# The shift row of an attention kernel, transposed on VectorE in blocks and carried by a DMA from SyncE

## The chip, the cores and the metric

The kernel runs on one core of a Trainium2 chip. The metric is the device time of one execution in microseconds (us), and of several runs the median. A core has TensorE for matmuls, VectorE (DVE), ScalarE (ACT), GpSimd (POOL) and SyncE (SP), which only issues DMAs here; each works through its own list of instructions, and the engines meet at semaphores.

## The reference, cut to what matters

```python
xn = _layernorm(x)                                  # x (4, 512, 128), fp32
xq = einsum('btd,hrd->bthr', xn, Q)                 # 16 heads, rank 64
xk = einsum('bud,hrd->buhr', xn, K)
scores = einsum('bthr,buhr->bthu', xq, xk) / sqrt(128)
attn = softmax(scores, axis=3)                      # over the 512 keys
a = einsum('bthu,bud,hde->bte', attn, xn, VO)
# top-1 gate over 8 experts with a capacity of 320 tokens each:
h = relu(einsum('ecm,emf->ecf', dispatched, w1) + b1[:, None, :])
expert_out = einsum('ecf,efm->ecm', h, w2) + b2[:, None, :]
out = x + a + combined                              # combined: expert rows times their gate
```

The softmax is computed as exp(score - row maximum). The kernel subtracts that maximum inside the score matmuls; the negated maximum of a query is called the shift here.

## The kernel before, in words

The 16 heads of 4 batches make 64 heads, numbered 0 to 63, in quads of four. Every engine runs a function `one(quad, k)` once for each head, a step; `Step(quad, k)` is the head whose scores run in it (`s`), and the same step also holds the row maxima of the next head (`s1`, k + 1), the values of the one before (`before`, k - 1), the output product of the one before that (`s2`, k - 2), and the projection to queries or keys of the head four further on (`a4`). Even `a4` makes the queries of two heads, odd `a4` their keys. Steps 0 to 3 are written out, and so are the four negative ones that fill the pipeline and two at the end that drain it; the steps between run in loops of one quad.

Queries and keys are split into a high and a low part, which together carry fp32's precision through faster matmuls. Four operands per head, in four buffers each, are laid out from these parts by SyncE's DMAs: `q_hh` (lines 335), `q_ml` (338), `k_hl` (342) and `k_1h` (345). Each is 128 rows by 512. Row 0 of `q_ml` holds the shift of the 512 queries and row 0 of `k_1h` ones, so that the second of the two matmuls of a score tile (line 1026) adds the shift.

The order of the work is the order in which the code is written; no scheduler moves it. In a step TensorE runs two maxima matmuls (line 1012: 128 queries against 512 keys, into one of the two banks `M[0]`, `M[1]`), four score matmuls (1025, 1026), eight of the output product (1069), the third maxima matmul, four score matmuls, the fourth maxima matmul, six value matmuls (1039 to 1041), two shift matmuls (1085), three of the projection (1100 to 1102) and six value matmuls. VectorE reduces each tile of maxima to one column (821). The two matmuls of line 1085 multiply two such columns each, `negmax`, by an identity `ident_r` and so turn them into rows 0 and 32 of `M[1]`; ScalarE copies row 0 into the first half of `q_ml`'s row (698), VectorE copies row 32 into the second (854). Line 1085 waits for the fourth maximum, the copies for line 1085, and the scores of the next step and the second maxima matmul for the copies.

ScalarE otherwise computes the exponentials twice (666 as fp32, 675 rounded to a high part), scales the output (659), copies the head output to `o_sb` (682) and makes the projection's high part (702). VectorE otherwise computes the exponentials' low part (830), two reciprocals (837), the sum into `acc` (859) and the projection's low part (865).

Beside the attention, the experts run between steps 11 and 12 (`EXPERTS_AT` is 3). Ahead of them GpSimd scatters the tokens to rows in HBM by expert (line 585, 16 indirect DMAs), which needs the rows zeroed first: the zero fill, line 428. SyncE issues the zero fill behind its share of step 0, two biases (431, 432) and the weights of the first experts (393, 396) behind its share of step 1, the first expert rows (401, 403) behind its share of step 9, and the projection weights of later heads (326) at the end of each of its steps.

The lines that decide when a score matmul may start, and where the shift goes, are:

```python
pe.wait_ge(q_ml_in[s.slot], (s.quad + 1) * 16)
pe.wait_ge(k_1h_in[s.slot], (s.quad + 1) * 16)
pe.wait_ge(shift_ok, s.n + 1)
pe.wait_ge(shift_rest_ok, s.n + 1)
scores(0)
```

Of the kernel before, what the change touches and what calls it, by code (L numbers as in the profile page):

```python
# [33 lines left out]
def attention_and_experts(nc, x, Q, K, VO, wg, w1, b1, w2, b2, out):  # L34
# [29 lines left out]
    with ctx:  # L64
# [33 lines left out]
        negmax = [sb(f"negmax{i}", [P, 2, 33], fp32r) for i in range(2)]  # L98
# [35 lines left out]
        ident_r = sb("ident_r", [P, P], fp32r)  # L134
# [9 lines left out]
        M = [bank("M0"), bank("M1")]  # L144
# [86 lines left out]
        shift_made = sem("shift_made")  # L231
        shift_ok = sem("shift_ok")
        shift_rest_ok = sem("shift_rest_ok")
# [63 lines left out]

        def laid_out(eng, quad, k, *sems):
# [13 lines left out]
        def _(sp):  # L312
# [33 lines left out]

            def one(quad, k):
                s, a3, a4, a6 = Step(quad, k), Step(quad, k + 3), Step(quad, k + 4), Step(quad, k + 6)
                if a4.real():
# [20 lines left out]
                    elif s.real():  # L370
# [6 lines left out]
                        lay_out_keys_again(a3, 0, a4)  # L377
                        lay_out_keys_again(a4, 1, a4)
# [45 lines left out]
            for k in range(-4, 1):  # L424
                one(0, k)

# [35 lines left out]
            for k in range(4):  # L462
                one(QUADS - 2, k)

# [10 lines left out]
        def _(pool):  # L475
# [20 lines left out]
            for i in range(2):  # L496
                pool.memset(negmax[i][:, :, :].bitcast(fp32), 0.0).then_inc(pad_ok, 1)
            pool.wait_ge(pad_ok, 10)
# [14 lines left out]
            def load_tokens(b):  # L513
                for half in range(2):
                    if b > 0 and half == 0:
                        pool.wait_ge(shift_made, b * H + 2)
                    elif b > 0:
                        pool.wait_ge(o_made, b * H)
# [99 lines left out]
        def _(act):  # L618
# [29 lines left out]
            def one(quad, k):  # L648
# [29 lines left out]
                if s2.real():  # L678
# [3 lines left out]
                    act.activation(o_sb[s2.par][:, :], values_bank(s2)[:, :], ACT.Copy).then_inc(o_ok, 1)  # L682
# [66 lines left out]
        def _(dve):  # L749
# [57 lines left out]
            dve.wait_ge(const_ok, 1)  # L807
            dve.tensor_copy(ident_r[:, :], ident[:, :]).then_inc(const_ok, 1)

            def one(quad, k):  # L810
# [3 lines left out]
                def maxima(tiles):  # L814
                    for j in tiles:
                        dve.wait_ge(m_made, s1.n * NT + j + 1)
                        if j == 0 and not s1.at_least(2):
                            dve.wait_ge(pad_ok, 10)
                        elif j == 0:
                            dve.wait_ge(shift_made, s1.n - 1)  # L820
                        dve.tensor_reduce(negmax[s1.par][:, j % 2, j // 2 * 32:j // 2 * 32 + 1], M[j % 2][:, :], AX.X, ALU.max,  # L821
                                          negate=True).then_inc(max_ok, 1)
# [17 lines left out]
                if s1.real():  # L840
                    maxima(range(0, 2))
# [3 lines left out]
                if s1.real():  # L845
                    maxima(range(2, NT))
                if s.real():
                    low_part(0)
                if s1.real():

                    dve.wait_ge(shift_made, s1.n + 1)
                    if not s1.at_least(4):
                        dve.wait_ge(pad_ok, 14)
                    dve.tensor_copy(q_ml[s1.slot][0:1, T // 2:T], M[1][32:33, 0:T // 2]).then_inc(shift_rest_ok, 1)
# [7 lines left out]
                if a4.real():  # L862
                    dve.wait_ge(hi_ok, a4.n + 1)
                    laid_out(dve, quad, k, (k_hl_in, 32) if k % 2 else (q_ml_in, 16))
                    dve.tensor_tensor(lo_part(a4), proj_bank(a4)[:, :], hi_part(a4).bitcast(fp32),
                                      ALU.subtract).then_inc(lo_ok, 1)
# [350 lines left out]
```

## Time and profile before

| what | value |
|---|---|
| time, median of 3 runs (lowest to highest) | 557.93 us (557.86 to 558.64) |
| the profiled execution, its own time | 558.25 us |
| its span; mean granted TensorE clock | 556.4 us; 0.984 |
| busy share of the span: TensorE, VectorE, ScalarE, GpSimd | 95%, 85%, 74%, 17% |
| moved by DMA; mean rate | 76.59 MB; 138 GB/s |

The profiled execution is one run of the program under the hardware profiler; its span runs from the first recorded instruction to the last, and what lies between the span and the time is start and end. All times in rows count from the span's start. A granted clock of 1.0 is TensorE at 2.4 GHz, 0.5 at 1.2 GHz. An engine's row that ends in "[0.78 <-PE SC L1026]" stood idle for 0.78 us ahead of it, until TensorE's line 1026 let it go. Matmuls are pipelined, so their printed durations overlap: what a matmul costs is the distance between starts.

### The profile page before, as it was taken

The page shows a single profiled execution, that of the slowest core. Times are in us where ns is not written, and L with a number is a line of the kernel's source. Part 1 is how long each engine was busy: PE and PEld are TensorE (multiplying, and loading weights), DVE is VectorE, ACT ScalarE, POOL GpSimd, SP SyncE. Part 2 cuts the span into 40 slices and gives each one's busy share as a digit, 9 for nine tenths or more (in the row PEclk, how much of TensorE's full clock was granted, in tenths as well). Part 3 has the DMA queues.
Part 4 walks back from the last instruction along what each step waited for, and adds up shares of the span by engine and source line. Part 5 has one row for each costly group of instructions (what it writes and reads, how often), then busy time and mean ns, then how long its engine had stood idle before and what let it go on. Part 6 is the DMA issues. An engine that isn't in the chain of part 4 may idle for free.

```text
span 556.4 us, 10988 instructions
## 1 busy us (share of the span) xinstructions
PE 529.7 (95%) x2761; PEld 438.3 (79%) x2761; DVE 473.7 (85%) x830; ACT 411.3 (74%) x746; POOL 95.2 (17%) x114
## 2 busy tenths in 40 slices
PE   3389999999999999999999999999999999999996
PEld 3277888878988888888888888888888888888884
DVE  6677999996647999999999999999999999999983
ACT  2556888882216888888888888888888888888885
POOL 6243873002214833000000020000000110000000
PEclk9688999999999999999999999999999999999999
DMA  9967865564554665555555565555555655555600
GB/s 247 202 172 193 201 167 142 127 146 109 150 151 120 170 176 123 132 132 132 132 120 122 121 158 120 122 132 132 132 129 120 163 122 123 121 122 132 155 17 19
DMA packets 63861, 76.59 MB, mean 138 GB/s; under 512 B 8896, under 2 KB 36576, under 8 KB 63840
## 3 DMA queue, kind: packets, MB, share of 16 engines
q1 hardware_dynamic: 59584, 70.05, 53.4%
q0 software_dynamic: 1664, 4.20, 2.4%
q10 hardware_dynamic: 2592, 2.10, 1.5%
q8 instruction: 9, 0.15, 0.1%
q14 instruction: 12, 0.10, 0.1%
HBM read 11.29 MB, written 4.72 MB: 29 GB/s over the span
## 4 chain that ended last, share of the span: by engine, by line
PE 92%; DVE 3%; DMA 2%; ACTq 1%; issue 1%; ACT 1%; SPq 0%
PE M L1012 11%; PE SC L1025 11%; PE OUT L1040 11%; PE OUT L1039 11%; PE SC L1026 10%; PE OUT L1041 10%; PE OUT L1069 10%; PE OUT L1100 3%; PE OUT L1101 3%; PE OUT L1102 3%; PE OUT L1166 2%; PE M L1166 2%; PE M L1085 1%; DMA k_hl<-lo_made 1%; PE SC L1155 1%; PE SC L1157 1%
## 5 line engine op out<-in xcount | busy, mean ns | idle before, releaser
L821 DVE TENSOR_REDUCE negmax<-M 128x1 fp32r<-128x512 f32 x256 | 170.2, 685 | 37.4 <-PE M L1012 33.8
L666 ACT ACTIVATE probs<-SC 128x1024 f32<-128x1024 f32 x128 | 133.5, 1043 | 69.8 <-PE SC L1026 69.8
L830 DVE TENSOR_TENSOR p_lo<-probs,p_hi 128x1024 fp32r<-128x1024 f32 x128 | 155.2, 1213 | 2.0 <-ACT p_hi L675 1.9
L675 ACT ACTIVATE p_hi<-SC 128x1024 fp32r<-128x1024 f32 x128 | 134.1, 1048 | 0.0
L1012 PE MATMUL M<-k_hl,q_hh 128*128 128x512 f32 x256 | 98.3, 426 | 9.4 <-DMA k_hl<-lo_made 7.6
L1025 PE MATMUL SC<-q_hh,k_hl 128*128 128x512 f32 x256 | 101.6, 397 | 0.0
L1026 PE MATMUL SC<-q_ml,k_1h 128*128 128x512 f32 x256 | 101.3, 396 | 0.0
L1040 PE MATMUL OUT<-p_hi,xa_cur 128*128 128x512 f32 x252 | 100.1, 397 | 0.0
L1039 PE MATMUL OUT<-p_hi,xa_cur 128*128 128x512 f32 x252 | 99.7, 396 | 0.0
L1041 PE MATMUL OUT<-p_lo,xa_cur 128*128 128x512 f32 x252 | 99.4, 394 | 0.0
L659 ACT ACTIVATE y_sb<-OUT,rden 128x128 f32<-128x128 f32 x256 | 80.5, 375 | 2.7 <-DVE rden L837 2.5
L1069 PEld LDWEIGHTS OUT<-VOp,o_sb 128*128 128x128 f32 x512 | 66.9, 191 | 6.4 <-ACT o_sb L682 1.1
L1069 PE MATMUL OUT<-VOp,o_sb 128*128 (+1 forms) x512 | 67.5, 275 | 0.7 <-ACT o_sb L682 0.7
L1012 PEld LDWEIGHTS M<-k_hl,q_hh 128*128 128x128 f32 x256 | 48.6, 192 | 20.3 <-issue 8.1
L1026 PEld LDWEIGHTS SC<-q_ml,k_1h 128*128 128x128 f32 x256 | 48.6, 190 | 11.2
L1039 PEld LDWEIGHTS OUT<-p_hi,xa_cur 128*128 128x128 f32 x252 | 47.6, 189 | 11.6 <-issue 0.3
L1041 PEld LDWEIGHTS OUT<-p_lo,xa_cur 128*128 128x128 f32 x252 | 47.5, 188 | 11.3
L1025 PEld LDWEIGHTS SC<-q_hh,k_hl 128*128 128x128 f32 x256 | 48.9, 191 | 9.1 <-issue 0.6
L1040 PEld LDWEIGHTS OUT<-p_hi,xa_cur 128*128 128x128 f32 x252 | 47.4, 188 | 10.7
L682 ACT ACTIVATE o_sb<-OUT 128x512 f32<-128x512 f32 x63 | 37.8, 600 | 24.0 <-PE OUT L1041 23.8
L520 POOL DMA_DIRECT2D xa_cur<-xa x8 | 6.1, 757 | 226.0 <-PE M L1085 217.8
L859 DVE TENSOR_TENSOR acc<-acc,y_sb 128x512 f32 (+1 forms) x64 | 42.9, 671 | 1.5 <-ACT y_sb L659 1.5
(169 smaller groups left out, 590.0 us busy)
## 6 DMA issues: line engine op xcount, KB each, us to landing
q_hh<-hi_made SPq DMA_DIRECT2D x124, 128.0 KB, 2.3
k_hl<-hi_made SPq DMA_DIRECT2D x62, 128.0 KB, 2.2
k_hl<-lo_made SPq DMA_DIRECT2D x62, 128.0 KB, 2.4
q_ml<-lo_made SPq DMA_DIRECT2D x62, 128.0 KB, 2.4
k_1h<-hi_made SPq DMA_DIRECT2D x62, 128.0 KB, 2.4
w_cur<-W SPq DMA_DIRECT2D x60, 128.0 KB, 2.0
w_cur<-in_L_ffn_w SPq DMA_DIRECT2D x16, 256.0 KB, 3.0
xa_cur<-xa POOLq DMA_DIRECT2D x8, 256.0 KB, 2.6
```

The source lines that it names most:

```text
L659: last = act.activation(y_sb[:, n, :], OUT[half][:, c:c + D], ACT.Copy, scale=rden[:, n:n + 1])
L666: act.activation(probs[half][:, :], SC[half][:, :], ACT.Exp, scale=SCALE)
L675: act.activation(p_hi[s.par][:, half * 2:half * 2 + 2, :].rearrange("p n t -> p (n t)"), SC[half][:, :], ACT.Exp, scale=SCALE).then_inc(p_ ...
L821: dve.tensor_reduce(negmax[s1.par][:, j % 2, j // 2 * 32:j // 2 * 32 + 1], M[j % 2][:, :], AX.X, ALU.max, negate=True).then_inc(max_ok, 1)
L830: dve.tensor_tensor(lo, probs[half][:, :], hi.bitcast(fp32), ALU.subtract).then_inc(p_lo_ok, 1)
L1012: pe.matmul(M[j % 2][:, :], q_hh[s1.slot][:, j * P:(j + 1) * P], k_hl[s1.slot][:, :], start=True, stop=True).then_inc(m_made, 1)
L1025: pe.matmul(o, k_hl[s.slot][:, key], q_hh[s.slot][:, :], start=True, stop=False)
L1026: last = pe.matmul(o, k_1h[s.slot][:, key], q_ml[s.slot][:, :], start=False, stop=True)
L1039: pe.matmul(o, xa_cur[:, 0, u, :], p_hi[before.par][:, u, :], start=u == 0, stop=False)
L1040: pe.matmul(o, xa_cur[:, 1, u, :], p_hi[before.par][:, u, :], start=False, stop=False)
L1041: last = pe.matmul(o, xa_cur[:, 0, u, :], p_lo[before.par][:, u, :], start=False, stop=u == NT - 1)
L1069: last = pe.matmul(OUT[n // 2][:, c:c + D + 1], o_sb[s2.par][:, n * P:(n + 1) * P], VOp[:, bass.ds(s2.h, 1), :].rearrange("d o e -> d (o e ...
```

## The change

The matmuls of line 1085, their identity `ident_r` and both copies into `q_ml` are gone. `negmax` is now one tile of 128 by 128, and the maximum of query tile j goes to column 32 j. Behind the fourth maximum VectorE transposes that tile in blocks of 32 by 32 into `shift_rows`: block (g, j) is transposed in place, so that row 32 g holds the shift of queries 32 g to 32 g + 31 of all four tiles. One DMA takes these four rows, 512 bytes each, to row 0 of `q_ml`. The row's queries are then in the order (g, j, i), no longer (j, g, i). So the low queries that fill the rest of `q_ml` are written in that order (VectorE, `from_natural`), the score matmul with `q_hh` reads the queries in that order, and ScalarE turns the head's output back into the natural order when it copies it to `o_sb`.

SyncE issues the DMA at the start of step k, for the head of step k + 1, and waits there for the transpose; for the first four heads ScalarE issues it. The third and fourth maxima matmul now stand together ahead of the second half of the scores. SyncE issues the two `k_1h` DMAs of an odd step one step later, behind the shift. The zero fill, the two biases and the two second expert weights move behind SyncE's share of step 3, the first weight one place up. GpSimd's reload of tokens waits for half of the values where it waited for line 1085, and SyncE runs the four steps of the last quad too.

The diff, cut to its core:

```diff
-        negmax = [sb(f"negmax{i}", [P, 2, 33], fp32r) for i in range(2)]
+        negmax = sb("negmax", [P, P])
+        shift_rows = sb("shift_rows", [P, P])
...
+        def from_natural(ap):
+            return ap.rearrange("p (j g i) -> p g j i", j=NT, g=4)
+        def from_blocked(ap):
+            return ap.rearrange("p (g j i) -> p g j i", j=NT, g=4)
...
+            def lay_out_shift(s):
+                sp.wait_ge(row_ok, s.n + 1)
+                sp.dma_start(q_ml[s.slot][0:1, :].rearrange("o (g i) -> o g i", g=NT).bitcast(fp32),
+                             shift_rows[0:P:32, :]).then_inc(shift_in[s.par], 16)
             def one(quad, k):
                 s, a3, a4, a6 = Step(quad, k), Step(quad, k + 3), Step(quad, k + 4), Step(quad, k + 6)
+                s1 = Step(quad, k + 1)
+                if s1.real() and not (isinstance(s1.n, int) and s1.n < 4):
+                    lay_out_shift(s1)
+                if k % 2 == 0 and Step(quad, k - 1).real() and a3.real():
+                    lay_out_keys_again(Step(quad, k + 2), 0, a3)
+                    lay_out_keys_again(a3, 1, a3)
...
-                        lay_out_keys_again(a3, 0, a4)
-                        lay_out_keys_again(a4, 1, a4)
...
-            for k in range(-4, 1):
+            for k in range(-4, 2):
                 one(0, k)
-
+            load_w1(0)
+            sp.wait_ge(w_ok, 4)
+            for k in range(2, 4):
+                one(0, k)
             sp.wait_ge(const_step, 1)
             sp.dma_start(rows_in[0:SLOTS, :].rearrange("(p c) m -> p c m", p=P),
                          zeros[:, :].unsqueeze(1).to_broadcast([P, SLOTS // P, D])).then_inc(zero_ok, 16)
-            one(0, 1)
             sp.dma_start(b1_raw, b1.rearrange("e (n f) -> (e n) f", f=P)).then_inc(bias_in, 16)
             sp.dma_start(b2_sb[:, :, :], b2.rearrange("(o e) m -> o e m", o=1).to_broadcast([P, E, D])).then_inc(bias_in, 16)
-            load_w1(0)
             for q in range(2):
                 load_w2(q, q)
-            sp.wait_ge(w_ok, 4)
-            for k in range(2, 4):
-                one(0, k)
...
-                    act.activation(o_sb[s2.par][:, :], values_bank(s2)[:, :], ACT.Copy).then_inc(o_ok, 1)
+                    act.activation(from_natural(o_sb[s2.par][:, :]), from_blocked(values_bank(s2)[:, :]), ACT.Copy).then_inc(o_ok, 1)
...
-                if s1.real():
-                    act.wait_ge(shift_made, s1.n + 1)
-                    if not s1.at_least(4):
-                        act.wait_ge(pad_ok, 14)
-                    act.activation(q_ml[s1.slot][0:1, 0:T // 2], M[1][0:1, 0:T // 2], ACT.Copy).then_inc(shift_ok, 1)
+                if isinstance(s1.n, int) and 0 <= s1.n < 4:
+                    act.wait_ge(row_ok, s1.n + 1)
+                    act.dma_start(q_ml[s1.slot][0:1, :].rearrange("o (g i) -> o g i", g=NT).bitcast(fp32),
+                                  shift_rows[0:P:32, :]).then_inc(shift_in[s1.par], 16)
...
+                    dve.wait_ge(max_ok, s1.n * NT + NT)
+                    if s.real():
+                        dve.wait_ge(shift_in[s.par], (s.quad * 2 + s.slot // 2 + 1) * 16)
+                    if not s1.at_least(4):
+                        dve.wait_ge(pad_ok, 13)
+                    dve.transpose(shift_rows[:, :], negmax[:, :]).then_inc(row_ok, 1)
...
-                    dve.tensor_copy(q_ml[s1.slot][0:1, T // 2:T], M[1][32:33, 0:T // 2]).then_inc(shift_rest_ok, 1)
...
-                        pe.matmul(o, k_hl[s.slot][:, key], q_hh[s.slot][:, :], start=True, stop=False)
+                        pe.matmul(o, k_hl[s.slot][:, key], from_natural(q_hh[s.slot][:, :]), start=True, stop=False)
...
-                    pe.wait_ge(shift_ok, s.n + 1)
-                    pe.wait_ge(shift_rest_ok, s.n + 1)
+                    pe.wait_ge(shift_in[s.par], (s.quad * 2 + s.slot // 2 + 1) * 16)
                     scores(0)
...
                 if s1.real():
-                    maxima(range(2, 3))
+                    maxima(1)
                 if s.real():
                     scores(1)
-                if s1.real():
-                    maxima(range(3, NT))
                 if before.real() and s.real():
                     values(0)
-                if s1.real():
-
-                    pe.wait_ge(max_ok, s1.n * NT + NT)
-                    for i in range(2):
-                        last = pe.matmul(M[1][0:33, i * P:(i + 1) * P], negmax[s1.par][:, i, :], ident_r[:, :], start=True, stop=True)
-                    last.then_inc(shift_made, 1)
```

Three places show what moves. The first is TensorE's order within a step, from the second half of the scores to the projection; `M` is the bank of maxima, `SC` that of scores, `OUT` that of values and projection. Before:

```order
L1025 MATMUL SC<-q_hh,k_hl 128x512
L1026 MATMUL SC<-q_ml,k_1h 128x512
L1012 MATMUL M<-k_hl,q_hh 128x512
L1039 MATMUL OUT<-p_hi,xa_cur 128x512
L1040 MATMUL OUT<-p_hi,xa_cur 128x512
L1041 MATMUL OUT<-p_lo,xa_cur 128x512
L1039 MATMUL OUT<-p_hi,xa_cur 128x512
L1040 MATMUL OUT<-p_hi,xa_cur 128x512
L1041 MATMUL OUT<-p_lo,xa_cur 128x512
L1085 MATMUL M<-ident_r,negmax 33x128 x2
L1100 MATMUL OUT<-xp,w_cur 128x512
```

Changed, from the two maxima matmuls on:

```order
L1022 MATMUL M<-k_hl,q_hh 128x512 x2
L1035 MATMUL SC<-q_hh,k_hl 128x512
L1036 MATMUL SC<-q_ml,k_1h 128x512
L1035 MATMUL SC<-q_hh,k_hl 128x512
L1036 MATMUL SC<-q_ml,k_1h 128x512
L1049 MATMUL OUT<-p_hi,xa_cur 128x512
L1050 MATMUL OUT<-p_hi,xa_cur 128x512
L1051 MATMUL OUT<-p_lo,xa_cur 128x512
L1049 MATMUL OUT<-p_hi,xa_cur 128x512
L1050 MATMUL OUT<-p_hi,xa_cur 128x512
L1051 MATMUL OUT<-p_lo,xa_cur 128x512
L1100 MATMUL OUT<-xp,w_cur 128x512
```

The fourth maxima matmul moved from behind the scores to ahead of them, next to the third, and the two matmuls of line 1085 are gone from between the values and the projection.

The second place is SyncE's order around the zero fill (`expert_rows_in<-eo`), in the steps that are written out; `w_cur<-W` are the projection weights of a later head. Before:

```order
L326 DMA w_cur<-W 128x256
L428 DMA expert_rows_in<-eo 2560x1x128
L335 DMA q_hh<-hi_made 64x512 x2
L338 DMA q_ml<-lo_made 64x512
L342 DMA k_hl<-hi_made 64x512
L342 DMA k_hl<-lo_made 64x512
L342 DMA k_hl<-hi_made 64x512
L342 DMA k_hl<-lo_made 64x512
L345 DMA k_1h<-hi_made 64x512 x2
L326 DMA w_cur<-W 128x256
L431 DMA eo<-in_L_ffn_b 32x128
L432 DMA b_sb<-in_L_ffn_b 128x1024
```

Changed, from the end of step 3's share on (the branch is the entry into the loop over quads):

```order
L351 DMA k_hl<-lo_made 64x512
L335 DMA w_cur<-W 128x256
L449 DMA expert_rows_in<-eo 2560x1x128
L451 DMA eo<-in_L_ffn_b 32x128
L452 DMA b_sb<-in_L_ffn_b 128x1024
L414 DMA w_cur<-in_L_ffn_w 128x4x128 x2
L455 UNCONDITIONAL_BRANCH
L358 DMA q_ml<-shift_rows 1x4x128
L354 DMA k_1h<-hi_made 64x512 x2
L344 DMA q_hh<-hi_made 64x512 x2
```

The zero fill, the biases and the two second weights moved from the shares of steps 0 and 1 to the end of that of step 3, and the first DMA behind them is the shift row of head 5.

The third place is SyncE's order ahead of the experts, where the first expert rows are loaded (`rows<-expert_rows_in`). Before:

```order
L345 DMA k_1h<-hi_made 64x512 x2
L326 DMA w_cur<-W 128x256
L401 DMA rows<-expert_rows_in 128x2x128
L403 DMA rows<-expert_rows_in 64x128
L401 DMA rows<-expert_rows_in 128x2x128
L403 DMA rows<-expert_rows_in 64x128
L393 DMA w_cur<-in_L_ffn_w 128x512
L335 DMA q_hh<-hi_made 64x512 x2
```

Changed:

```order
L335 DMA w_cur<-W 128x256
L419 DMA rows<-expert_rows_in 128x2x128
L421 DMA rows<-expert_rows_in 64x128
L419 DMA rows<-expert_rows_in 128x2x128
L421 DMA rows<-expert_rows_in 64x128
L411 DMA w_cur<-in_L_ffn_w 128x512
L358 DMA q_ml<-shift_rows 1x4x128
L354 DMA k_1h<-hi_made 64x512 x2
L344 DMA q_hh<-hi_made 64x512 x2
```

The two `k_1h` DMAs moved from ahead of the expert rows to behind them, and the shift row of head 11 now stands between.

## Rows read from the trace of the kernel before

**Rows 1.** The page, the chain that ended last, share of the span by engine

```profile
PE 92%; DVE 3%; DMA 2%; ACTq 1%; issue 1%; ACT 1%; SPq 0%
```

**Rows 2.** The timeline of TensorE within one step: start us, us, engine line op out<-in

```profile
301.39 0.39 PE L1026 MATMUL SC<-q_ml,k_1h 128*128 128x512 f32 x1
...
301.85 0.39 PE L1026 MATMUL SC<-q_ml,k_1h 128*128 128x512 f32 x1
...
305.75 0.28 PE L1085 MATMUL M<-ident_r,negmax 128*33 128x128 f32 x2
...
306.39 0.40 PE L1102 MATMUL OUT<-xp,w_cur 128*128 x1
```

**Rows 3.** The timeline of TensorE, first score matmul of steps 5 and 11

```profile
73.11 0.40 PE L1025 MATMUL SC<-q_hh,k_hl 128*128 128x512 f32 x1
...
117.03 0.40 PE L1025 MATMUL SC<-q_hh,k_hl 128*128 128x512 f32 x1
```

**Rows 4.** The list of TensorE's waits: us in total, times, longest us

```profile
PE M L1012 <- DMA k_hl<-lo_made: 7.6, 1, 7.6
...
PE M L1085 <- DVE negmax L821: 1.6, 2, 0.8
```

**Rows 5.** The timeline of ScalarE and VectorE in that step and behind it

```profile
306.08 1.08 ACT L675 ACTIVATE p_hi<-SC 128x1024 fp32r<-128x1024 f32 x1
...
307.35 1.21 DVE L830 TENSOR_TENSOR p_lo<-probs,p_hi 128x1024 fp32r<-128x1024 f32 x1
308.59 0.69 DVE L865 TENSOR_TENSOR lo_made<-OUT,hi_made 128x512 fp32r<-128x512 f32 x1
309.20 1.28 DVE L821 TENSOR_REDUCE negmax<-M 128x1 fp32r<-128x512 f32 x2
310.39 0.28 DVE L837 RECIPROCAL rden<-OUT 128x2 f32<-128x2 f32 x2
```

**Rows 6.** The timeline of step 0: a waiting maxima matmul's weights, the next matmul

```profile
32.53 0.19 PEld L1012 LDWEIGHTS M<-k_hl,q_hh 128*128 128x128 f32 x1 [1.26 <-DVE negmax L821]
...
32.87 0.40 PE L1025 MATMUL SC<-q_hh,k_hl 128*128 128x512 f32 x1
```

**Rows 7.** The timeline of SyncE's queue: start us, us of the issue

```profile
54.30 0.59 SPq L431 DMA_DIRECT2D eo<-in_L_ffn_b  x1
...
69.06 0.60 SPq L345 DMA_DIRECT2D k_1h<-hi_made  x1
...
70.34 0.60 SPq L326 DMA_DIRECT2D w_cur<-W  x1
...
117.23 0.59 SPq L393 DMA_DIRECT2D w_cur<-in_L_ffn_w  x1
```

**Rows 8.** DMA issues, single instances: count, KB, us from issue to landing

```profile
expert_rows_in<-eo SPq DMA_DIRECT2D x1, 1280.0 KB, 6.4
...
eo<-in_L_ffn_b SPq DMA_DIRECT2D x1, 16.0 KB, 1.9
...
q_ml<-lo_made SPq DMA_DIRECT2D x1, 128.0 KB, 4.9
...
w_cur<-in_L_ffn_w SPq DMA_DIRECT2D x1, 256.0 KB, 3.9
```

**Rows 9.** Line 396, the two second expert weights: duration ns, first and last start

```profile
L396 SPq DMA_DIRECT2D w_cur<-in_L_ffn_w x2: 434/470/507, 55.9 to 56.4; - x2
...
DMA to landing us min/median/max: 5.9/6.5/7.1
```

**Rows 10.** Busy time of PE, PEld, DVE, ACT, POOL; clock, DMA share, GB/s

```profile
23.00:29.40 6.40, 5.26 (x15) 3.33 (x16) 3.25 (x6) 1.87 (x6) 2.39 (x4) 0.50 0.79 172
```

**Rows 11.** The timeline of VectorE at the start

```profile
11.02 1.29 DVE L788 TENSOR_TENSOR W<-OUT,W 128x512 fp32r<-128x512 f32 x2 [1.22 <-ACT W L626]
...
14.49 0.23 DVE L808 CAST ident_r<-ident 128x128 fp32r<-128x128 f32 x1
```

**Rows 12.** The scatter of token rows: duration ns, first and last start us

```profile
L585 POOL DMA_INDIRECT expert_rows_in<-xn,idx_in x16: 963/974/1878, 63.0 to 85.5; - x16
```

More of the change, by code:

```diff
@@ L230, in attention_and_experts @@
         max_ok = sem("max_ok")
-        shift_made = sem("shift_made")
-        shift_ok = sem("shift_ok")
-        shift_rest_ok = sem("shift_rest_ok")
+        shift_in = [sem(f"shift_in{i}") for i in range(2)]
+        row_ok = sem("row_ok")
+        half_made = sem("half_made")
         scores_made = sem("scores_made")
@@ L463, in _ @@
                 one(QUADS - 2, k)
+            for k in range(4):
+                one(QUADS - 1, k)
             for b in range(B):
@@ L812, in one, with maxima @@
                 s2, s1, a4 = Step(quad, k - 2), Step(quad, k + 1), Step(quad, k + 4)
-                def maxima(tiles):
-                    for j in tiles:
+                def maxima(half):
+                    for j in range(half * 2, half * 2 + 2):
                         dve.wait_ge(m_made, s1.n * NT + j + 1)
-                        if j == 0 and not s1.at_least(2):
-                            dve.wait_ge(pad_ok, 10)
+                        if j == 0 and not s1.at_least(1):
+                            dve.wait_ge(pad_ok, 9)
                         elif j == 0:
-                            dve.wait_ge(shift_made, s1.n - 1)
-                        dve.tensor_reduce(negmax[s1.par][:, j % 2, j // 2 * 32:j // 2 * 32 + 1], M[j % 2][:, :], AX.X, ALU.max,
-                                          negate=True).then_inc(max_ok, 1)
+                            dve.wait_ge(row_ok, s1.n)
+                        dve.tensor_reduce(negmax[:, j * 32:j * 32 + 1], M[j % 2], AX.X, ALU.max, negate=True).then_inc(max_ok, 1)
                 def low_part(half):
@@ L840, in one @@
                 if s1.real():
-                    maxima(range(0, 2))
+                    maxima(0)
                 if s2.real():
@@ L994, in one, with maxima @@
                 a3, a4 = Step(quad, k + 3), Step(quad, k + 4)
-                def maxima(tiles):
-                    for j in tiles:
-                        if j == 0:
-                            pe.wait_ge(q_hh_in[s1.slot], (s1.quad + 1) * 32)
-                            pe.wait_ge(k_hl_in[s1.slot], (s1.quad + 1) * 32)
-                            if s.real():
-                                pe.wait_ge(max_ok, s.n * NT + NT - 1)
-                            else:
-                                pe.wait_ge(w_ok, 4)
-                        elif j == 1:
-                            if s1.at_least(1):
-                                pe.wait_ge(shift_ok, s1.n)
-                                pe.wait_ge(shift_rest_ok, s1.n)
-                        else:
+                def maxima(half):
+                    if half == 0:
+                        pe.wait_ge(q_hh_in[s1.slot], (s1.quad + 1) * 32)
+                        pe.wait_ge(k_hl_in[s1.slot], (s1.quad + 1) * 32)
+                        if not s.real():
+                            pe.wait_ge(w_ok, 4)
+                    for j in range(half * 2, half * 2 + 2):
+                        if s1.at_least(1) or j > 1:
                             pe.wait_ge(max_ok, s1.n * NT + j - 1)
-                        pe.matmul(M[j % 2][:, :], q_hh[s1.slot][:, j * P:(j + 1) * P], k_hl[s1.slot][:, :],
-                                  start=True, stop=True).then_inc(m_made, 1)
+                        pe.matmul(M[j % 2], q_hh[s1.slot][:, j * P:(j + 1) * P],
+                                  k_hl[s1.slot][:, :], start=True, stop=True).then_inc(m_made, 1)
                 def scores(half):
@@ L1041, in values @@
                         last = pe.matmul(o, xa_cur[:, 0, u, :], p_lo[before.par][:, u, :], start=False, stop=u == NT - 1)
-                    if half == 1:
-                        last.then_inc(o_made, 1)
+                    last.then_inc(o_made if half == 1 else half_made, 1)
                 if s1.real():
-                    maxima(range(0, 2))
+                    maxima(0)
                 if s.real():
```

31 lines of the change are left out of this document (12 added, 19 removed).

## The prediction, made before the changed kernel ran

> **What bounds the kernel now.** I read the page first: 92% of the chain of waits that ended last lies on TensorE [rows 1]. So a change is worth what it takes from TensorE's queue or makes that queue wait. Next came the timeline of one step (of the 64 heads, numbered 0 to 63). The reader is to see matmuls of 512 columns that start 0.23 us apart, with two exceptions: around the two shift matmuls of line 1085, from whose start to that of the last projection matmul 0.64 us pass [rows 2]. Between the first score matmuls of steps 5 and 11 lie 43.92 us, so a step takes 7.32 us [rows 3]. In the list of waits TensorE waits long only before step 0, 7.6 us for a layout of keys; in front of line 1085 it waits 1.6 us, in two instances at the start [rows 4]. Then I followed one step through ScalarE and VectorE [rows 5, 6], and last I read SyncE's issues and the landings of its DMAs, because the shift will now come through that queue [rows 7 to 9].
>
> **What goes from TensorE.** Without line 1085 the last projection matmul would start two pitches later, 0.47 us, where it now takes 0.64: 0.17 us a step, and the TensorE floor of a step is 7.15 us.
>
> **What takes part of it back.** The fourth maxima matmul moves up directly behind the third. It overwrites the bank of the second and so waits for the second maximum on VectorE. That closes a loop over two steps: scores, the step's exponentials and high parts on ScalarE, the low part and the projection's low part on VectorE, two maxima, the fourth maxima matmul, and on to the scores after next. From rows: from the last score matmul of the first half, 301.85, to the end of ScalarE's last high part of the step, 306.08 + 1.08, 5.31 [rows 2, 5]; a semaphore, some 0.05; from the low part to the projection's low part 1.24; to the first maximum 0.61; two maxima 1.28 [rows 5]; a semaphore 0.05. Together 8.54. A maxima matmul that waited for its maximum loads its weights at 32.53 and lets the next matmul start at 32.87, 0.34 [rows 6]. From there it is 4 score, 6 value, 3 projection, 6 value, 2 maxima and 3 score matmuls to the start of the loop, 24 pitches of 0.23 or 5.6. The loop is 14.5, a step 7.24. Rounding in a sum of so many terms is about 0.05, so I take 7.22, that is 0.10 us a step; bounds 0.05 (the matmul waits longer) and 0.17 (the loop closes under the floor). Steps 2 to 10 and 12 to 62 are 60: 6.0 us, between 3.0 and 10.2.
>
> The waits of 1.6 us in front of line 1085 go [rows 4], but in steps 0 and 1 the fourth maxima matmul now waits about 0.6 us longer than the third; I take 1.0, bounds 0 and 1.6. Gain in all: 7.0.
>
> **What is put on VectorE and ScalarE.** The transpose is not in the trace. Its bounds are a copy of the same 128x128 elements, 0.23, and an operation on 512 elements from PSUM, 0.69 [rows 11, 5]; I take the copy, since the size is the same. It replaces the copy of half a row, and the low part behind it waits for ScalarE anyway; even 0.69 costs nothing. The strided reading of the projection and of the head outputs: VectorE took 1.29 for two operations written in runs of 128, 0.65 each, against 0.69 in one run [rows 11, 5], so no surcharge; upper bound 0.05 on every second step, inside the 3.0 above. ScalarE loses an operation and has no stall of its own on the path.
>
> **The shift's way in a steady step.** First maximum at 309.20, two maxima 1.28, two more 1.28, the reciprocals of 0.28 between [rows 5], a transpose of 0.23: the row is ready at about 312.3. A small DMA, 16 KB, landed 1.9 us after its issue [rows 8], so 314.3. The scores that need it start at 301.16 + 2 x 7.32 = 315.8. About 1.5 us to spare (1.0 with the late bound of the transpose), hidden by the values and projection matmuls. If that cover is gone, see rival C. The two key DMAs that now stand behind the shift are needed two steps later and cost nothing.
>
> **The one place where it is not hidden: step 5.** SyncE issues the zero fill, the two biases and two expert weights directly behind step 3's share, and the shift row of step 5 only behind them. When: before, two key DMAs at 69.06 stood ahead of the head weights at 70.34 [rows 7]; they are moved, so the weights go out at 69.06 and the zero fill 0.64 later at 69.70. The zero fill landed 6.4 us after its issue: 76.1. The rest of the burst was in the queue once before: the first bias, issued at 54.30, landed at 56.2 (1.9), and the second of the two expert weights, issued at 56.4, at 63.5 (7.1) [rows 7 to 9]. That is 7.3 us for 1280 KB (by their shapes 512 for the second bias, 256 for the first weight, 2 x 256 for the second ones), and without the 256 KB that now go earlier four fifths, 5.8. So the burst ends at 81.9 and the shift row of 2 KB behind it at about 82.1. The first scores of step 5 started at 73.11 [rows 3]; both ends follow step 4, so an earlier start of the kernel moves them together. TensorE stands still for 9.0 us, and VectorE and ScalarE with it. Bounds: 1.5 if the queue does not hold the small DMA (SyncE's five issues alone end at about 72.5; landing 74.5), and 10 if the scatter of the token rows, which starts when the zero fill has landed, slows the burst.
>
> The Trainium skill (DMA: Bandwidth & Descriptors, section Queues, rings and completion order) says that each DMA engine takes the descriptors of one issuing engine's ring in order, yet that completion is not first-in first-out per issuing engine, as a DMA may use fewer than all sixteen. By the first half the row waits out the burst; by the second it could land early, which is rival B. The trace agrees with the first half, 5.9 and 7.1 us for two DMAs behind the burst [rows 9]; no run here shows a DMA on fewer engines yet.
>
> After such a stand the clock is at its lower level: TensorE had waited 7.6 us before step 0 [rows 4], and in the 6.40 us behind it the granted clock was 0.50, 1.2 GHz, with 5.26 busy [rows 10]. At half the clock a busy stretch of 5.2 us gives half the work, so I take 2.4; bounds 0 and 3.0.
>
> **Step 11.** The shift row of step 11 is issued behind the four loads of expert rows and the second expert weight. That weight went out at 117.23, landing after 3.9 [rows 7, 8]; without the two key DMAs (1.28) it goes out at 115.95 and lands at 119.9, the shift just behind at 120.0. The scores started at 117.03 [rows 3]: 3.0 us, bounds 1.7 (issue at 116.6, landing after 2.0) and 3.5.
>
> The later zero fill also delays the scatter on GpSimd, from 63.0 to 76.1; its sixteen operations took until 85.5 + 1 [rows 12], so it now ends near 100, and the loads that wait for it stand just ahead of the expert weight at 117.23 [rows 7]. Hidden. The first four rows go out from ScalarE's queue, which has no such burst ahead; nothing, at most 1 us in step 3.
>
> **The sum.** The profiled execution took 558.25 (span 556.4 and 1.85 around it). 558.25 - 7.0 + 9.0 + 2.4 + 3.0 = 565.65. The median of the runs is 557.93, 0.32 lower, so the forecast is 565.3 us. Its own range, all bounds of gain and waits taken together without the case that the queue lets the row pass: 560.0 to 570.5.
>
> **Rivals.** A is the forecast, chance 0.70; its far ends reach into no change and faster, 0.02 each.
>
> B, faster: the small DMA passes the burst. For it speaks that it is four runs of 512 bytes and may sit on few engines; against it that a 128 KB DMA behind the same burst took 4.9 us [rows 8]. Then step 5 costs 1.5, step 11 1.7, the clock does not fall: 557.93 - 7.0 + 3.2 = 554.1 (549.3 with the largest gain). Chance 0.15.
>
> C, much slower: the row is late in every step. It decides from a landing time of about 3.4 us on (1.9 plus 1.5 to spare). At the 4.9 of a DMA behind a burst each of 60 steps would lose 1.5, 90 us in all; at 3.9, as for step 11, 30 us: 595. Against it: in the steady state no such burst stands ahead. Chance 0.06.
>
> D, TensorE reads queries in runs of 32 elements more slowly: 256 score matmuls. No row shows it; if each took the pitch of the half clock, 0.2 us more, that is 51 us. For nothing at all speaks that VectorE's runs cost nothing. Chance 0.04.
>
> E, no change: gains at their upper bound, 10.2 + 1.6 = 11.8, against a burst that drains in two thirds of its time, 6 + 2.4 + 3 = 11.4. Chance 0.05.
>
> **How the numbers follow.** Faster: B and the low end of A, 0.17; within 0.2% (1.1 us, about what a measurement of this kernel can tell from no change): E and a piece of A, 0.07; slower: 0.76. The range of 8 in 10 reaches down into E and part of the way to B, 556.5, and up to A's own end, 570.5; B's centre, C and D stay out.
>
> **What would show it.** In the list of waits of the changed kernel, TensorE's score matmul waits for the DMA of q_ml from shift_rows once for 8 to 10 us near 72 and once for 2 to 3 near 125, with a half clock behind the first; the median landing of that DMA is about 2 us, its maximum about 10. The distance of first scores in the later steps is 7.15 to 7.27. The forecast is wrong if that maximum is below 4 us (B), if the wait stands in every step (C), or if score matmuls lie more than 0.23 apart (D).

## The result, and the profile after

The changed kernel took 568.49 us in the median of four runs (567.56 to 569.30), the kernel before 558.28 beside it: a ratio of 1.0177, 95% interval 1.0149 to 1.0206. The forecast was 565.3 us. The profiled executions have spans of 556.4 and 565.4 us, and the following is read from these two.

The chain of waits of the changed kernel, share of the span by engine, answers to [rows 1]:

```profile
PE 81%; ACT 4%; DVE 4%; DMA 3%; issue 3%; SPq 3%; ACTq 1%; DVEq 0%
```

TensorE's part of the chain fell from 92% to 81%. TensorE's list of waits (us in total, times, longest) says on whom it waits now, beside what it waited for before [rows 4]:

```profile
PE SC L1035 <- DMA q_ml<-shift_rows: 11.3, 2, 9.3
...
PE OUT L1077 <- DVE lo_made L882: 2.4, 1, 2.4
```

The two waits for the shift row are those that were forecast, 9.3 us before step 5 and 1.95 before step 11. The 2.4 us for VectorE's low part were not.

The start of the first score matmul of every step, in the two traces, gives the account. A minus is time won:

| stretch | before, us | after, us | difference | forecast |
|---|---|---|---|---|
| up to step 2 | 51.15 | 49.38 | -1.8 | -1.0 |
| 51 steps in which nothing special happens, each | 7.32 | 7.18 | -6.8 in all | -6.0 |
| step 3 to 4 | 7.34 | 10.38 | +3.0 | 0 |
| step 4 to 5 | 7.31 | 16.66 | +9.35 | +9.0 |
| step 5 to 6 | 7.32 | 8.64 | +1.3 | +2.4 |
| step 10 to 11 | 7.31 | 9.29 | +2.0 | +3.0 |
| step 11 to 12, with the experts | 52.38 | 53.88 | +1.5 | 0 |
| steps 34 to 35 and 50 to 51, both together | 14.62 | 15.88 | +1.25 | 0 |
| from the start of step 60 to the end | 35.63 | 34.79 | -0.8 | 0 |

The sum is +9.0, the difference of the spans.

SyncE's queue around step 5 (start us, us of the issue), which answers to [rows 7], and the first score matmul of that step:

```profile
70.62 0.63 SPq L449 DMA_DIRECT2D expert_rows_in<-eo  x1
71.31 2.86 SPq L451 DMA_DIRECT2D eo<-in_L_ffn_b  x1
74.21 1.21 SPq L452 DMA_DIRECT2D b_sb<-in_L_ffn_b  x1
75.47 1.10 SPq L414 DMA_DIRECT2D w_cur<-in_L_ffn_w  x2
76.70 0.59 SPq L358 DMA_DIRECT2D q_ml<-shift_rows  x1
...
83.61 0.79 PE L1035 MATMUL SC<-q_hh,k_hl 128*128 128x512 f32 x1 [9.31 <-DMA q_ml<-shift_rows]
```

The row was transposed by 70.96, went out at 76.70 and was there at 83.6. The forecast had the zero fill at 69.70 and the row there at 82.1. Nearly half of the delay passed before the row was issued at all: the issue behind the zero fill took 2.86 us, where others take 0.6.

The two stretches behind the waits (length, busy time of PE, PEld, DVE, ACT, POOL, granted clock, DMA share, GB/s) answer to [rows 10]:

```profile
83.61:87.61 4.00, 4.00 (x16) 3.48 (x17) 0.65 (x3) 1.81 (x4) 3.09 (x4) 0.64 0.76 205
...
130.28:134.90 4.62, 4.62 (x17) 4.07 (x18) 1.21 (x4) 2.93 (x6) 0.00 (x0) 0.63 0.60 142
```

A mean clock of 0.64 over 4.00 us is 2.9 us at 1.2 GHz and the rest at 2.4; at half speed those 2.9 us do the work of 1.45. Step 5 to 6 took 8.64 us where a step takes 7.18, 1.46 more. The clock also fell behind the wait of 1.95 us before step 11, to a mean of 0.63 over 4.62 us, 3.4 us at the lower level; step 11 to 12 took 1.5 us longer.

The wait that was not forecast is on VectorE and GpSimd. Their timelines at the end of step 2, first of the changed kernel, then of the kernel before:

```profile
55.34 4.52 DVE L843 TENSOR_TENSOR p_lo<-probs,p_hi 128x1024 fp32r<-128x1024 f32 x1 [0.34 <-ACT p_hi L692]
...
55.30 3.48 POOL L523 TENSOR_TENSOR xa<-xn,xa 128x1536 fp32r<-128x1536 f32 x1
```

```profile
55.28 1.18 POOL L578 TENSOR_TENSOR rows<-rows,spare 128x16 f32<-128x16 f32 x1
56.52 2.10 POOL L579 CAST idx_in<-rows 128x16 uint32<-128x16 f32 x1
58.58 3.50 POOL L506 TENSOR_TENSOR xa<-xn,xa 128x1536 fp32r<-128x1536 f32 x1
...
55.16 1.22 DVE L830 TENSOR_TENSOR p_lo<-probs,p_hi 128x1024 fp32r<-128x1024 f32 x1
...
57.35 1.21 DVE L830 TENSOR_TENSOR p_lo<-probs,p_hi 128x1024 fp32r<-128x1024 f32 x1
```

After the change VectorE waited 0.34 us for ScalarE ahead of its low part; in that gap GpSimd's subtraction began, 0.04 us earlier than the low part, and the low part ended 1.08 us after the subtraction: it stood still meanwhile. Before the change VectorE had no gap there. Two small operations of GpSimd, 0.22 and 0.20 us elsewhere, took 1.18 and 2.10 and ended within 0.1 us of VectorE's two low parts, and the subtraction ran under VectorE's reductions. TensorE meets the delay in step 3. The same shows at the end of step 33, where GpSimd adds the experts' rows to the output and a low part takes 2.01 us instead of 1.23, and 16 steps later.

### The profile page after: what moved, and what is told of

Its sections match the earlier page's. It is cut to its first block, busy times and chain, and to the rows that moved or that the text cites. A ratio compares the mean times of both kernels' runs of the same rounds, so it can differ in the third digit from the quotient of the medians.

```text
span 565.4 us, 10543 instructions
## 1 busy us (share of the span) xinstructions
PE 525.9 (93%) x2633; PEld 436.1 (77%) x2633; DVE 468.6 (83%) x829; ACT 398.9 (71%) x682; POOL 89.9 (16%) x113
## 4 chain that ended last, share of the span: by engine, by line
PE 81%; ACT 4%; DVE 4%; DMA 3%; issue 3%; SPq 3%; ACTq 1%; DVEq 0%
PE SC L1035 10%; PE M L1022 10%; PE SC L1036 10%; PE OUT L1049 9%; PE OUT L1051 9%; PE OUT L1050 9%; PE OUT L1077 9%; PE OUT L1101 2%; PE OUT L1102 2%; PE OUT L1100 2%; PE OUT L1166 2%; PE M L1166 2%; DMA q_ml<-shift_rows 2%; DVE negmax L835 1%; ACT p_hi L692 1%
## 5 line engine op out<-in xcount | busy, mean ns | idle before, releaser
L843 DVE TENSOR_TENSOR p_lo<-probs,p_hi 128x1024 fp32r<-128x1024 f32 x128 | 160.0, 1250 | 26.6 <-ACT p_hi L692 26.2
L835 DVE TENSOR_REDUCE negmax<-M 128x1 f32<-128x512 f32 x256 | 164.0, 682 | 7.3 <-PE M L1022 3.8
L1035 PE MATMUL SC<-q_hh,k_hl 128*128 128x512 f32 x256 | 103.0, 403 | 11.3 <-DMA q_ml<-shift_rows 11.3
L1022 PE MATMUL M<-k_hl,q_hh 128*128 128x512 f32 x256 | 89.4, 428 | 10.6 <-DMA k_hl<-lo_made 7.3
L1077 PEld LDWEIGHTS OUT<-VOp,o_sb 128*128 128x128 f32 x512 | 68.6, 194 | 9.9 <-DVE lo_made L882 2.9
L1077 PE MATMUL OUT<-VOp,o_sb 128*128 (+1 forms) x512 | 69.7, 279 | 3.1 <-DVE lo_made L882 2.4
```

The costliest lines, as they stand in the source:

```text
L835: dve.tensor_reduce(negmax[:, j * 32:j * 32 + 1], M[j % 2], AX.X, ALU.max, negate=True).then_inc(max_ok, 1)
L843: dve.tensor_tensor(lo, probs[half][:, :], hi.bitcast(fp32), ALU.subtract).then_inc(p_lo_ok, 1)
L1022: pe.matmul(M[j % 2], q_hh[s1.slot][:, j * P:(j + 1) * P], k_hl[s1.slot][:, :], start=True, stop=True).then_inc(m_made, 1)
L1035: pe.matmul(o, k_hl[s.slot][:, key], from_natural(q_hh[s.slot][:, :]), start=True, stop=False)
L1077: last = pe.matmul(OUT[n // 2][:, c:c + D + 1], o_sb[s2.par][:, n * P:(n + 1) * P], VOp[:, bass.ds(s2.h, 1), :].rearrange("d o e -> d (o e ...
```

## The experiments

Executions of one kernel with the change lie some 5 us apart (560.42 to 565.40 us in one of them), and part of that comes before the places that the edits touch: in the ten kernels with the change step 2 started anywhere between 46.7 and 50.3 us. So the readings rest on the steps in the traces. "Theory Q" is the forecast's: the row waits in SyncE's queue for the burst of the zero fill, the biases and the weights.

**The burst back in its old place.**

```diff
-            for k in range(-4, 2):
+            for k in range(-4, 1):
                 one(0, k)
+            # the zero fill
+            one(0, 1)
+            # both biases
             load_w1(0)
+            # both load_w2
             sp.wait_ge(w_ok, 4)
             for k in range(2, 4):
                 one(0, k)
-            # the zero fill, both biases, both load_w2
```

> The zero fill, the two biases and the first three expert weights are issued where the kernel before issued them (behind SyncE's share of steps 0 and 1); all else is as changed. Theory Q (the shift row of step 5 waits its turn in SyncE's queue behind the burst): TensorE's wait for q_ml from shift_rows before step 5 falls from 9.3 us to nothing, the half clock behind it goes too (step 5 to 6 takes 7.2 instead of 8.6), 10.8 us in all: about 557.7 against 568.5. The rows of heads 1 to 3 come from ScalarE's queue and are not late. Rival B (the bytes of the burst hold the DMA engines, whatever queue a row is in): up to 6 us of waiting for shift_rows moves to steps 1 to 3, about 562 to 564. In both the 10.4 us from step 3 to 4 and the 1.95 us before step 11 stay.

Measured: 556.02 us, ratio 0.9949 to the kernel before (0.9923 to 0.9976). Steps 4 to 6 take 7.19 and 7.18 us. But one wait for a row came up instead, in step 3 (ScalarE's issue and TensorE's matmul):

```profile
59.41 0.47 PE L1036 MATMUL SC<-q_hh,k_hl 128*128 128x512 f32 x1 [1.72 <-DMA q_ml<-shift_rows]
...
54.27 0.52 ACTq L714 DMA_DIRECT2D q_ml<-shift_rows  x1
```

The row of head 3, issued by ScalarE while the biases and weights moved in SyncE's queue, took 5 us. So the place of the burst makes the wait before step 5, and a row in another queue is not free of it either. The expectation missed at step 3 to 4: it took 8.48 us, not 10.4, and step 2 to 3 took 9.07. The two together, 17.55 us, are as long as in the changed kernel (17.57), so the late row of head 3 cost no time beyond the delay from VectorE that is there anyway.

**The row of head 5 from ScalarE.** SyncE leaves out head 5's row; ScalarE's condition becomes `0 <= s1.n < 4 or s1.n == 5`; for this the steps of quad 1 are written out on both engines.

> The burst stays where the change put it; the shift row of head 5 alone is issued by ScalarE, at the place where ScalarE issues those of heads 0 to 3. Theory Q: the wait before step 5 falls from 9.3 to between 0 and 1 us; the row and the keys of head 6, still behind the burst in SyncE's queue, are then late by 3 to 6 us before step 6, so the time falls by 3 to 6 us, to 562 to 565. Rival B: the row of head 5 lands no sooner, the wait before step 5 stays at 8 to 9 us and the time at about 568.

Measured: 564.55 us. Step 4 to 5 takes 7.19 us: no wait. The next row, still in SyncE's queue, is late instead:

```profile
PE SC L1037 <- DMA q_ml<-shift_rows: 8.3, 2, 6.6
```

6.6 us before step 6, somewhat more than expected; the other 1.7 are those before step 11. But ScalarE had issued row 5 at 70.44, in the same moment as the zero fill, and its packets moved at 71.6, ahead of the first of the zero fill (71.97). That left open whether another queue helps once the zero fill's bytes move, so a later issue was tried.

**The same, issued 2 us later,** behind ScalarE's high part of the projection.

> As the run in which ScalarE issues the shift row of head 5, but some 2.5 us later in ScalarE's order, behind the projection's high part, when the zero fill is already moving (issue at about 72.9, the scores ready at about 73.6). If only the order within a queue counts, the row lands some 2 us after its issue and the wait before step 5 is 1 to 2 us. If the bytes of the other queue hold the DMA engines up as well, but take turns with the row, it lands 4 to 5 us after its issue, as the row of head 3 did with the burst back in its old place: wait 3 to 5 us. If the queue makes no difference, it stays 8 to 9 us.

One execution, 561.08 us. The longest wait in the list is that before step 5; ScalarE's issue is below it:

```profile
PE SC L1042 <- DMA q_ml<-shift_rows: 4.9, 2, 3.2
...
72.51 0.50 ACTq L724 DMA_DIRECT2D q_ml<-shift_rows  x1
```

3.2 us, the middle case. The row's first packet moved at 75.69, 3.2 us after the issue, when 2554 of the 2592 packets of 512 bytes of the zero fill and the first bias had started: it passed the second bias and the weights, and next to nothing of the zero fill. Of the 9.3 us some two thirds go with the place in SyncE's queue, its slow issues included; the rest stays in another queue, if the row is issued while the zero fill moves.

The Trainium skill (DMA: Bandwidth & Descriptors, section Queues, rings and completion order) says that each DMA engine goes round between the queues that have work for it, a packet at a time. The row in the other queue was there 4.1 us after its issue (72.51 to 76.58), where SyncE's took 6.9 (76.70 to 83.61), and that it went ahead of the bytes queued behind the zero fill agrees with that. That it took a turn inside the zero fill is not shown, and why it came so late there stays open.

**The zero fill alone behind step 3.** The first bias goes behind step 1's share, the second bias and the two second weights behind the rows of heads 7, 8 and 9.

> Of the burst behind step 3 only the zero fill stays there (1280 of 2320 KB); the first bias goes behind step 1's share, the second bias and the second weights behind the shift rows of heads 7, 8 and 9. Theory Q (the row waits for the bytes ahead of it): the zero fill lands 6.6 us after its issue at about 70.6, the row behind it at about 77.5, so the wait before step 5 is 3 to 4 us instead of 9.3, and the time 560 to 563. Rival (the row waits for the scatter on GpSimd, which starts when the zero fill has landed, or for a queue that is busy at all): 7 to 9 us, 567 to 568.

Measured: 563.42 us; the wait before step 5 is

```profile
PE SC L1043 <- DMA q_ml<-shift_rows: 5.0, 2, 3.1
```

3.1 us with 1280 KB ahead of the row, 9.3 with 2320. The row was there at 78.14 and the scatter on GpSimd began at 78.61, so here the row waited for none of it. The median lies a little above the range, the profiled execution (560.42 us) inside it. Step 3 to 4 took 11.93 us, 10.38 in the changed kernel: TensorE's wait of 2.4 us in it is the same, but the granted clock of the step was 0.86 here and 1.00 there.

**The row of head 11 ahead of the expert rows.** `lay_out_shift(Step(2, 3))` goes ahead of SyncE's wait for the scatter.

> The shift row of head 11 is issued ahead of the four loads of expert rows and the second expert weight instead of behind them. Theory Q: the 1.95 us wait before step 11 goes, and the half clock in the 4.7 us behind it with it (step 11 to 12 in 52.4 instead of 53.9 us): 3.4 us, about 565.1. Rival B: the wait stays at 1 to 2 us because the same bytes move at the same time, 568. A third view, that the clock there does not depend on the wait: 566.5.

Measured: 565.47 us. Step 10 to 11 takes 7.18 us, and only the wait before step 5 is left in the list. The order made this wait: 2.1 us. Step 11 to 12 takes 52.24 instead of 53.88 at a granted clock of 1.00, but that does not settle the third view, on the clock. In seven kernels with a wait of 1.7 to 1.95 us before step 11 the clock behind it fell to 0.63 in two (the changed kernel and the one with GpSimd later) and stayed at 1.00 in five. First the wait that is left in this run, then the stretch behind step 11 in the run with the zero fill alone (columns as above):

```profile
PE SC L1036 <- DMA q_ml<-shift_rows: 9.0, 1, 9.0
```

```profile
124.95:129.55 4.60, 4.60 (x24) 3.92 (x25) 2.55 (x6) 3.29 (x7) 0.00 (x0) 1.00 0.61 145
```

So a wait of this length may bring the lower level or not: it did behind 1.86 us in one kernel and did not behind 1.90 in another. Why stays open.

**GpSimd later.**

```diff
+            pool.wait_ge(lo_ok, 7)
             low_tokens(1, NT, TILES)
...
                 pool.wait_ge(acc_ok, (b + 1) * H)
+                pool.wait_ge(lo_ok, (b + 1) * H + 6)
                 add_rows(b)
```

> GpSimd's subtraction for the tokens of batches 1 to 3 and its two later sums into acc wait for the projection's low part of the step in which they run, so that they begin where VectorE turns to the maxima. Theory P (VectorE's subtraction of two SBUF operands and GpSimd's elementwise operations can't run together, and the one that is in first holds the other up): the longest low part falls from 4.52 us to about 1.25, step 3 to 4 takes 7.2 instead of 10.4 us, and steps 34 to 35 and 50 to 51 take 7.2 instead of 7.94: 4.7 us, about 563.8. Rival: the long low part comes from something else at that time (its operands, ScalarE), and stays: 568.5. The waits before steps 5 and 11 stay in both.

Measured: 563.23 us. Steps 3 to 4, 34 to 35 and 50 to 51 all take 7.19 us. GpSimd's subtraction is as long as before and the low part short again:

```profile
57.59 3.50 POOL L523 TENSOR_TENSOR xa<-xn,xa 128x1536 fp32r<-128x1536 f32 x1 [1.89 <-DVE lo_made L884]
...
55.68 1.22 DVE L845 TENSOR_TENSOR p_lo<-probs,p_hi 128x1024 fp32r<-128x1024 f32 x1 [0.33 <-ACT p_hi L694]
```

The gap of 0.33 us on VectorE is still there; what went is the operation that slipped in. The Trainium skill (SBUF — State Buffer, section SBUF: two separate sides) says that VectorE and GpSimd share one pair of SBUF ports, locked for a whole instruction by whichever starts first, and that a VectorE operation with two SBUF inputs takes part in it. The traces agree: 4.52 us for the low part when GpSimd was first by 0.04, and 1.18 instead of 0.22 for an operation of GpSimd when VectorE's low part was first by 0.12. The recorded starts do not show the order every time: the cast that took 2.10 began 0.23 us ahead of VectorE's sum into `acc` (56.75) and was held up all the same.

**The fourth maxima matmul back behind the scores.**

> The changed kernel with the fourth maxima matmul back behind the second half of the scores, as before the change. The fourth maximum, the transpose and the row's DMA then come 1.0 to 1.2 us later in a step. Theory S (a steady step is bound by TensorE's own matmuls and the row has about 1 us to spare): the row is late by 0 to 0.3 us, a step takes 7.2 to 7.5 us, 569 to 585 in all. If the row has more to spare than 1.2 us: 7.18 us, 568.5. If the early fourth matmul itself closes a loop that costs the step time, as the prediction had it: the step gets shorter, 7.15 us, 566.7.

Measured: 564.99 us. A steady step is 7.17 us (two first score matmuls, one step apart):

```profile
303.50 0.40 PE L1035 MATMUL SC<-q_hh,k_hl 128*128 128x512 f32 x1
...
310.67 0.40 PE L1035 MATMUL SC<-q_hh,k_hl 128*128 128x512 f32 x1
...
307.98 0.56 SPq L358 DMA_DIRECT2D q_ml<-shift_rows  x1
```

The low part's group (busy us, mean ns, idle us before it), in this kernel and in the changed one:

```profile
L843 DVE TENSOR_TENSOR p_lo<-probs,p_hi 128x1024 fp32r<-128x1024 f32 x128 | 158.5, 1239 | 2.5 <-ACT p_hi L692 1.9 <-issue 0.3
```

```profile
L843 DVE TENSOR_TENSOR p_lo<-probs,p_hi 128x1024 fp32r<-128x1024 f32 x128 | 160.0, 1250 | 26.6 <-ACT p_hi L692 26.2 <-issue 0.3
```

The row, issued 2.7 us ahead of its use, is still in time, and the step is not longer but 0.01 shorter: moving the fourth matmul up won nothing, and no loop through it costs anything. It is what opened VectorE's gap: 26.6 us of idle time ahead of the low parts with it, 2.5 without. Step 34 to 35 takes 7.17 us though GpSimd is left as it was. Yet step 3 to 4 (11.66 us) and step 50 to 51 (8.20) still show a collision. The low part that delays step 3 had no gap ahead of it here, and GpSimd's subtraction had begun 0.51 us earlier, under VectorE's sum into `acc`:

```profile
52.32 3.93 POOL L523 TENSOR_TENSOR xa<-xn,xa 128x1536 fp32r<-128x1536 f32 x1
...
52.83 4.50 DVE L843 TENSOR_TENSOR p_lo<-probs,p_hi 128x1024 fp32r<-128x1024 f32 x1
```

So a gap makes the collision likelier at best; it is not needed for it.

**The kernel before with the late burst.**

> The kernel before with one thing of the change alone: the zero fill, the biases and the second expert weights are issued behind SyncE's share of step 3. No shift row goes through SyncE's queue there. Theory Q: what stands behind the burst (queries, keys and weights of heads 8 and later) is needed two steps later or more, so step 4 to 6 keep their 7.3 us and the time is 558.2, within 1 us. Rival: the late burst costs by itself, because layouts or operands come late: 561 to 567.

Measured: 562.12 us, ratio 1.0081 (1.0061 to 1.0101): slower without any shift row in the queue. Step 6 to 7 takes 10.03 us. TensorE's waits in that stretch:

```profile
PE OUT L1098 <- DMA w_cur<-W: 1.3, 1, 1.3
PE M L1010 <- DMA k_hl<-lo_made: 0.9, 1, 0.9
```

The projection weights and the keys behind the burst came late as well; the two waits are 2.2 of the 2.7 us that the step lost. Expectation and forecast had called them covered, since they are needed two steps later; a burst that takes 13 us from the first issue to the last landing (70.33 to 83.67) is longer than the cover. In the changed kernel neither wait stands in TensorE's list: TensorE stands still for the row meanwhile.

**All repairs together.** The zero fill behind step 0, the first bias and weight behind step 1, one larger load behind each of the rows of heads 5, 6 and 7, row 11 first, GpSimd later.

> All repairs together: the zero fill behind SyncE's share of step 0 and the first bias and first weight behind that of step 1, as before the change; the second bias and the two second weights one each behind the shift rows of heads 5, 6 and 7; the shift row of head 11 ahead of the expert rows; GpSimd's subtraction and sums started behind the projection's low part. If the queue, the port and the rows are all that cost the change time, every step from 2 to 10 and 12 to 59 takes 7.18 to 7.20 us, TensorE's list of waits has no shift_rows in it, and the time is 549 us, 1.6% under the kernel before. If the bytes of the burst cost the same wherever they stand, it is 553 to 556.

Measured: 547.96 us, ratio 0.9831 to the kernel before (0.9810 to 0.9852). No shift row is left in TensorE's list of waits. One step, 7 to 8, takes 8.30 us; VectorE and GpSimd there:

```profile
82.80 2.36 DVE L855 TENSOR_TENSOR p_lo<-probs,p_hi 128x1024 fp32r<-128x1024 f32 x1 [0.30 <-ACT p_hi L704]
...
82.76 1.31 POOL L619 TENSOR_TENSOR w_lo<-w_cur,w_hi 128x512 fp32r<-128x512 f32 x1
```

Again GpSimd was first by 0.04 us, this time with the low part of an expert weight. So that was moved as well.

> As the run with all repairs, and GpSimd's low part of the first expert weight waits for the projection's low part of step 7, so that it too misses VectorE's gap. If the 2.36 us low part in step 6 (instead of 1.24) was held up by it, step 7 to 8 takes 7.2 instead of 8.3 us and the time is 546.9; if something else, 548.0.

Measured: 548.31 us, ratio 0.9822 (0.9799 to 0.9846). Step 7 to 8 takes 7.18, as all others to step 11. The time is no lower: step 2 started 1.9 us later in this execution. The two can't be told apart by time; both beat the kernel before by 1.7 to 1.8% and the changed one by 3.6% (547.96 and 548.31 to 568.49).

## Why the forecast came out as it did

**The wait before step 5, 9.0: held,** by size (9.3) and by cause. Removing the burst removed it, and 45% of the bytes less took two thirds off. Two parts of the working were wrong and changed its sum little: SyncE's own issues, put at an end of 72.5, lasted to 76.7, and the order within SyncE's queue is not all, since TensorE still waited 3.2 us for a row that ScalarE's queue carried. Rival B, that the small DMA passes the burst, was wrong within SyncE's queue: the row was there only some 0.5 us before the last weight ahead of it had landed (83.6 and 84.1).

**The clock, 2.4 behind step 5 and nothing behind step 11: mis-sized.** The step that failed took the 5.2 us of busy time from the start of the kernel as the length of the lower level. Behind step 5 that lasted 2.9 us, worth 1.45. Behind step 11 it came too and cost 1.5, which by the other runs it need not have.

**Step 11, 3.0: mis-sized,** 1.95. The place and cause held: the row came just behind the expert weight. The term that was off is that weight's landing, put at 3.9 us after its issue; it took 2.9.

**The steady step, 0.10 won: mis-sized.** It is 0.137. The failed step is the loop over two steps of 14.5 us, summed from rows: with the fourth maxima matmul moved or not, a step takes 7.17 to 7.19 us, and no wait of TensorE stands in it. It is TensorE's own matmuls that set the step, some 0.03 above the 7.15 that was worked out.

**VectorE, cost nothing: failed.** The transpose's price was right (0.31 us, between the bounds of 0.23 and 0.69), and so was the sentence that the low part waits for ScalarE anyway. The step that failed is "costs nothing": it left GpSimd out, whose operations can hold a low part up. Steps 3, 34 and 50 lost 4.7 us to it against an undisturbed 7.18, and a later GpSimd gave them back. What let GpSimd in is shown in part only. VectorE stood idle for 26.6 us ahead of its low parts after the change, 2.0 before, and with the fourth matmul moved back step 34 was free of the collision, steps 3 and 50 were not. This is the largest term that the forecast lacked; a larger gain and the smaller terms of the clock and of step 11 set off most of it. That the sum of 7.4 us came so near the 9.0 between the spans (10.2 between the medians) is luck in that part.

**The start, 1.0: 1.8,** within the scatter of the start.

**No slower reading on TensorE: held.** Score matmuls of the permuted queries start 0.23 us apart, and their mean is 403 ns against 397.

**Layouts behind the burst, cost nothing: failed,** though without effect on the time: the late burst alone made the kernel before 4.1 us slower.

## What to carry to other kernels

A small DMA on the critical path inherits the queue it is put in: list every byte that can stand ahead of it, at every place of the program and not only in the steady loop, and put bulk transfers behind it in pieces shorter than its slack. When a change shifts two engines against each other or opens a gap on one, ask which of their operations may now meet and hold each other up; a start that is tied to the neighbour's progress (here one wait on a semaphore) was worth 4.7 us.

## What the runs showed of the hardware that was not expected

- The DMA that SyncE issued directly behind the zero fill of 2560 runs of 512 bytes took 2.78 to 3.06 us to issue in the eight kernels in which it follows at once, where others take about 0.6.
- VectorE's block transpose of 128 by 128 fp32 elements took 311 to 315 ns in all 64 instances.
- Behind waits of TensorE for a shift row of 3.1 to 9.9 us the clock fell every time (means of 0.50 to 0.68 over the next 4.6 us, in all seven kernels that had one); behind the waits of 2.4 to 2.5 us in step 3 in four kernels of six (the run with the zero fill alone is one); behind those of 1.7 to 1.95 us before step 11 in two of seven.
- A row of 2 KB from ScalarE's queue moved 1.2 us after its issue when it was issued together with the zero fill of 1280 KB, and 3.2 us after it, behind nearly all of the zero fill, when it was issued 2.8 us later than that.
